# A graph kernel's self loops, its exact rows for large counts, and the places of its weight pieces

### Which function is being tuned?

```python
x = x + L0_gnn(layernorm(x))      # W (1024x1024) built from edge weights at [src, dst]; x @ W.T + bias
x = x + L0_ffn(layernorm(x))      # mixture of 8 experts, top 2
# L1_gnn, with row, col = the edges and one more self loop for each of the 1250 nodes:
h = layernorm(x) @ W.T + b
deg = zeros(1250).at[row].add(1.0);  norm = deg[row]**-0.5 * deg[col]**-0.5
x = x + segment_sum(norm[:, None] * h[col], row)
# L1_ffn: w1 (4096x1024), w2 (1024x4096) rounded to -1, 0, 1 times a scale; activations to 8 bits
x = x + L1_ffn(layernorm(x))
```

### What was edited?

The counts start with ones on the diagonal: once at_h is cleared, ScalarE copies the unit matrix to its ten diagonal blocks. The four unit-matrix products of each sum tile go, and so does the 1.0 added to the degree. The 20 matmuls for large counts move: the first eight lie in the linear layer's product 4, two in each of the products 5 to 9, and two in sum tile 0, all in banks 6 and 7. The pieces shift by two: pieces 0 and 1 are transposed in the linear layer's last product, sum tile 0 has 2 to 8, seven follow in each tile, tile 8 has 58 to 63, and tile 9 has none. VectorE makes four pieces ahead of the sum (it was two, and four more just after the linear layer), and ScalarE makes fsgn three pieces ahead of its copies (it was two). The order of two early loads changes, and the sum read of tile 8 comes after the first quantisation.

```diff
@@ -347,6 +347,7 @@
         s_zero = sem("s_zero")
         s_nat = sem("s_nat")
         s_nil = sem("s_nil")
+        s_loops = sem("s_loops")
         s_edge = sem("s_edge")
         s_off = sem("s_off")
         s_flag = sem("s_flag")
@@ -506,7 +507,7 @@
 
         def pieces_of(i):
 
-            return range(7 * i, min(7 * i + 7, 64))
+            return range(2 + 7 * i, min(9 + 7 * i, 64))
 
         def pairs(eng, body, n=NT, peeled=2):
 
@@ -704,12 +705,17 @@
             sp.wait_ge(s_mix, 2 * NT)
             for n in range(3, NF - 1):
                 ternary_rows(n)
+
+            def next_rows(n):
+                sp.wait_ge(s_fq, 4 + n - NF + 1)
+                ternary_rows(n)
+
+            for n in range(NF, NF + 2):
+                next_rows(n)
             sp.wait_ge(s_mmread, 2 + R_LIN1 + NT)
-            for n in range(NF - 1, 64):
-
-                if n >= NF:
-                    sp.wait_ge(s_fq, 4 + n - NF + 1)
-                ternary_rows(n)
+            ternary_rows(NF - 1)
+            for n in range(NF + 2, 64):
+                next_rows(n)
 
 
             res = out[0:(NT - 1) * P, :].rearrange("(t p) d -> t p d", p=P)
@@ -774,7 +780,7 @@
             g.iota(nat_h[:, :, P + 1], [[P, 3]], base=0, channel_multiplier=1, **ok).then_inc(s_iota, 1)
             g.iota(w_at[:, :, :], [[WIN, 2], [WIN * P, 2]], base=0, channel_multiplier=WIN, **ok).then_inc(s_iota, 1)
             g.memset(zero[:, :], 0.0).then_inc(s_nil, 1)
-            g.memset(at_h[:, :, :].rearrange("p t c -> p (t c)").bitcast(F32), 0.0).then_inc(s_zero, 1)
+            g.memset(at_h[:, :, :].rearrange("p t c -> p (t c)").bitcast(F32), 0.0).then_inc(s_nil, 1)
             g.iota(iota_f[:, :], [[1, CAPW]], base=0, channel_multiplier=0, **ok).then_inc(s_iota, 1)
             g.memset(ones16[:, :], 1.0).then_inc(s_iota, 1)
             g.iota(iota_j[:, :, :], [[1, P], [0, SLOTS]], base=0, channel_multiplier=0, **ok).then_inc(s_iota, 1)
@@ -988,7 +994,8 @@
                               skip_group_check=True)
                 last.then_inc(s_piece, 1)
 
-            pe.wait_ge(s_zero, 4)
+            pe.wait_ge(s_zero, 3)
+            pe.wait_ge(s_loops, 1)
             pe.wait_ge(s_rows, 1)
             with pe.Fori(0, pe.value_load(rounds_i[0:1, 0:1], min_val=1, max_val=FINAL)) as r:
                 tables(r, 0)
@@ -1034,6 +1041,27 @@
                     pe.wait_ge(s_xth, turned(n) + 1)
                     pe.wait_ge(s_xtl, turned(n) + 1)
 
+            def weight_piece(n):
+
+
+                pe.wait_ge(s_fq, 4 + n + 1)
+                pe.wait_ge(s_fc, n + 1)
+                packed = fq[:, n % 2, :].bitcast(F16)
+                for k in range(KD // 2):
+                    last = tr(bank16(4 + n % 4)[:, k * P:(k + 1) * P], packed[:, k * P:(k + 1) * P], id16[:, :])
+                last.then_inc(s_ft, 1)
+
+            def moved_rows(k):
+
+                if k == 0:
+                    pe.wait_ge(s_atfix, 2)
+                pe.wait_ge(s_hsh, k + 1)
+                for h in range(2):
+                    last = mm(ps[LAST - 2:LAST - 2 + SEL, 6 + h, :], sel[:, k, :], hs_h[:, k, h * 512:(h + 1) * 512],
+                              start=(k == 0), stop=(k == NT - 1))
+                if k == NT - 1:
+                    last.then_inc(s_hsc, 1)
+
             def product(n, u, rh, rl):
 
 
@@ -1042,6 +1070,12 @@
                 for k in range(KD):
                     if k == 3 and n not in (R_LIN1 - 1, R_LIN1 + NT - 1) and not by_transfer(n + 1):
                         transposes(n + 1, 1 - u)
+                    if n == R_LIN1 + 4 and k >= 4:
+                        moved_rows(k - 4)
+                    if n > R_LIN1 + 4 and k == 4:
+                        moved_rows(n - R_LIN1 - 1)
+                    if n == R_LIN1 + NT - 1 and k in (2, 5):
+                        weight_piece(k // 5)
                     if k == KD - 1 and n < R_LIN1:
                         logits_of(n, u)
                     for a, (lhs, rhs) in enumerate(((xth, rh), (xth, rl), (xtl, rh))):
@@ -1202,47 +1236,30 @@
             normalised(R_LIN1, lambda i, u: product(R_LIN1 + i, u, gwt_h, gwt_l))
 
 
-            pe.wait_ge(s_atfix, 2)
             pe.wait_ge(s_hsh, NT - 1)
             pe.wait_ge(s_hsl, 1 + NT - 1)
-
-            def weight_piece(n):
-
-
-                pe.wait_ge(s_fq, 4 + n + 1)
-                pe.wait_ge(s_fc, n + 1)
-                packed = fq[:, n % 2, :].bitcast(F16)
-                for k in range(KD // 2):
-                    last = tr(bank16(4 + n % 4)[:, k * P:(k + 1) * P], packed[:, k * P:(k + 1) * P], id16[:, :])
-                last.then_inc(s_ft, 1)
+            FIXED = 5
 
             for i in range(NT):
                 u = i % 2
 
                 pe.wait_ge(s_aggread, i + 1)
 
-                for a, rhs in enumerate((hs_h, hs_l)):
-                    for h in range(2):
-                        mm(ps[:, 2 * u + h, :], id16[:, :], rhs[:, i, h * 512:(h + 1) * 512], start=(a == 0), stop=False)
                 todo = list(pieces_of(i))
                 for b in range(NT):
-                    if i == 0 and b == NT - 1:
-                        pe.wait_ge(s_hsh, NT)
-                        for h in range(2):
-                            for k in range(NT):
-                                last = mm(ps[LAST - 2:LAST - 2 + SEL, 2 + h, :], sel[:, k, :], hs_h[:, k, h * 512:(h + 1) * 512],
-                                          start=(k == 0), stop=(k == NT - 1))
-                        last.then_inc(s_hsc, 1)
-                        weight_piece(todo.pop(0))
+                    if i == 0 and b == 4:
+                        moved_rows(NT - 1)
+                    if i == 0 and b == FIXED:
                         pe.wait_ge(s_hsfix, 2)
                     for a, rhs in enumerate((hs_h, hs_l)):
                         for h in range(2):
                             last = mm(ps[:, 2 * u + h, :], at_h[:, b, i * P:(i + 1) * P], rhs[:, b, h * 512:(h + 1) * 512],
-                                      start=False, stop=(b == NT - 1 and a == 1))
-                    if todo and b >= 3 and (i > 0 or b < NT - 1):
+                                      start=(b == 0 and a == 0), stop=(b == NT - 1 and a == 1))
+                    if todo and b >= (FIXED if i == 0 else 3):
                         weight_piece(todo.pop(0))
-                assert not todo
                 last.then_inc(s_agg, 1)
+                for n in todo:
+                    weight_piece(n)
 
             def ffn_in(i, u, first=False):
 
@@ -1372,7 +1389,11 @@
                 cp(old[:, :, :].rearrange("p t d -> p (t d)").bitcast(F32), zero[:, 0:1].to_broadcast([P, KD * D // 2]),
                    ACT.Copy).then_inc(s_zero, 1)
 
-            act.wait_ge(s_iota, 4)
+            act.wait_ge(s_nil, 2)
+            act.wait_ge(s_iota, 7)
+            for t in range(NT):
+                last = cp(at_h[:, t, t * P:(t + 1) * P], id16[:, :], ACT.Copy)
+            last.then_inc(s_loops, 1)
             act.wait_ge(s_rows, 1)
             with act.Fori(0, act.value_load(rounds_i[0:1, 0:1], min_val=1, max_val=FINAL)) as r:
                 act.wait_ge(s_idx, r + 1)
@@ -1530,9 +1551,9 @@
 
             def h_high(i, u):
 
-                if i == NT - 1:
+                if i >= NT - 2:
                     act.wait_ge(s_swh, 1)
-                    for n in range(2):
+                    for n in range(2 * (i - NT + 2), 2 * (i - NT + 2) + 2):
                         upper_sign(n)
                 act.wait_ge(s_mmread, 2 + R_LIN1 + i + 1)
                 flat = hs_h[:, :, :].rearrange("p t d -> p (t d)")
@@ -1558,8 +1579,8 @@
 
             act.wait_ge(s_mm, 1 + R_LIN1 + NT)
             for n in range(64):
-                if n + 2 < 64:
-                    upper_sign(n + 2)
+                if 4 <= n + 3 < 64:
+                    upper_sign(n + 3)
                 if n == 32:
                     act.wait_ge(s_hsl, 1 + NT)
                 act.wait_ge(s_ft, 2 + n + 1)
@@ -2160,7 +2181,7 @@
                 split_low(0, q)
 
             dve.wait_ge(s_deg, 1)
-            v.tensor_scalar(dinv[:, 1, :], ps[:, 3, 0:NT], 1.0, None, ALU.add).then_inc(s_degp, 1)
+            v.tensor_copy(dinv[:, 1, :], ps[:, 3, 0:NT]).then_inc(s_degp, 1)
             dve.wait_ge(s_dinv, 1)
             v.tensor_scalar(dinv[:, 1, :], dinv[:, 0, :], SH, None, ALU.mult).then_inc(s_dinv2, 1)
             v.tensor_scalar(dinv[:, 2, :], dinv[:, 0, :], 1.0 / SH, None, ALU.mult).then_inc(s_dinv2, 1)
@@ -2236,23 +2257,20 @@
                     mixed(i + 3, 1)
                     mixed_statistics(i + 3)
 
-                if i == NT - 1:
-                    weight_piece(0)
-                    weight_piece(1)
+                if i >= NT - 2:
+                    for n in range(2 * (i - NT + 2), 2 * (i - NT + 2) + 2):
+                        weight_piece(n)
 
                 dve.wait_ge(s_hsl, i + 1)
                 dve.wait_ge(s_mm, 1 + R_LIN1 + i + 1)
```

(22 more changed lines are left out.)

### What does the profiler show before the change?

One profiled execution on the slowest core, in us unless ns is written; L12 is line 12 of the kernel. 1 busy time (PEld: TensorE's weight loads), 2 busy tenths in 40 slices (PEclk: granted clock), 3 DMA queues, 4 the chain that ended last, 5 costly groups with the idle time before them and its releaser, 6 DMA issues.

```text
span 1101.2 us, 17362 instructions
## 1 busy us (share of the span) xinstructions
PE 988.2 (90%) x6766; PEld 541.9 (49%) x6766; DVE 743.5 (68%) x1042; ACT 459.4 (42%) x559; POOL 130.8 (12%) x140
## 2 busy tenths in 40 slices
PE   0799769998499999999869899899989999999997
PEld 0688635554466666665534344344434444444443
DVE  7999668886655656668688654799967655555540
ACT  3388635561344444444522114588823111111121
POOL 6200033321211111000142200011100000000000
PEclk9998879999599999999979999899999999999999
DMA  4657505652677767764537864588610555554530
GB/s 130 217 193 252 171 4 205 248 196 93 233 260 266 264 246 258 262 232 141 191 126 198 165 164 159 192 287 285 231 39 20 125 114 114 113 114 113 114 90 34
DMA packets 166031, 188.90 MB, mean 172 GB/s; under 512 B 126505, under 2 KB 126827, under 8 KB 161871
## 3 DMA queue, kind: packets, MB, share of 16 engines
q1 hardware_dynamic: 159567, 165.47, 48.3%
q0 software_dynamic: 6400, 22.55, 6.6%
HBM read 137.98 MB, written 35.33 MB: 157 GB/s over the span
## 4 chain that ended last, share of the span: by engine, by line
PE 73%; DVE 11%; issue 5%; ACT 5%; DMA 5%; another core or an unknown queue 0%; DVEq 0%; POOL 0%; SPq 0%; ACTq 0%; POOLq 0%
PE ps L1049 18%; PE ps L1257 13%; PE ps L1286 13%; PE ps L1155 8%; PE ps L1171 6%; PE ps L1240 3%; ACT fsgn L1546 2%; PE ps L1112 2%; DVE w1l L2042 1%; DMA xt<-xt_d 1%; DVE fq L2204 1%; DMA eo_d<-eo 1%; PE ps L944 1%; PE ps L962 1%; PE ps L971 1%
## 5 line engine op out<-in xcount | busy, mean ns | idle before, releaser
L1257 PE MATMUL ps<-w1q,xqt 128*128 128x512 fp8e4 x640 | 141.3, 382 | 4.9 <-DVE x L2261 4.9
L1286 PE MATMUL ps<-w2q,hqt 128*128 128x512 fp8e4 x640 | 140.8, 379 | 1.4 <-DVE out_t L2319 1.4
L1585 ACT ACTIVATE hf<-ps,fs 128x512 f32<-128x512 f32 x80 | 54.9, 687 | 183.2 <-PE ps L1257 183.2
L2300 DVE TENSOR_REDUCE hm<-hf 128x1 f32<-128x512 f32 x80 | 54.2, 685 | 78.3 <-ACT hf L1585 78.3
L1257 PEld LDWEIGHTS ps<-w1q,xqt 128*128 128x128 f16 x640 | 62.8, 98 | 81.2 <-issue 7.2
L1286 PEld LDWEIGHTS ps<-w2q,hqt 128*128 128x128 f16 x640 | 62.2, 98 | 75.8 <-DVE out_t L2319 1.9
L1049 PE MATMUL ps<-wt_h,xt 128*128 128x512 f16 x320 | 87.2, 386 | 2.9 <-issue 2.9
L1049 PE MATMUL ps<-gwt_h,xt 128*128 128x512 f16 x320 | 85.3, 388 | 4.9 <-DMA xt<-xt_d 4.0
L1155 PE MATMUL ps<-xdh,w1h 128*128 128x314 f16 x256 | 77.0, 301 | 3.7 <-DVE w1l L2042 2.7
L1155 PE MATMUL ps<-xdh,w1l 128*128 128x314 f16 x256 | 76.4, 298 | 0.0
L1155 PE MATMUL ps<-xdl,w1h 128*128 128x314 f16 x256 | 76.2, 298 | 0.0
(11 more groups left out here) (316 smaller groups left out, 1931.8 us busy)
## 6 DMA issues: line engine op xcount, KB each, us to landing
abs_in<-in_L_ffn_w SPq DMA_DIRECT2D x32, 1024.0 KB, 6.4
wstage<-in_L_ffn_w SPq DMA_DIRECT2D x32, 1024.0 KB, 8.5
fnat_b<-in_L_ffn_w SPq DMA_DIRECT2D x28, 512.0 KB, 5.0
fnat_a<-in_L_ffn_w SPq DMA_DIRECT2D x27, 512.0 KB, 5.2
eo_d<-eo SPq DMA_DIRECT2D x16, 512.0 KB, 2.9
hq_d<-hq SPq DMA_DIRECT2D x8, 1024.0 KB, 6.3
xs_d<-xs_all SPq DMA_DIRECT2D x10, 512.0 KB, 2.9
bias_b<-in_L_ffn_w SPq DMA_DIRECT2D x9, 512.0 KB, 5.7
```

The costliest lines, as they stand in the source:

```text
L1257: last = mm(ps[:, n % 4, :], xqt[:, u, k, :], w1q[:, k // 2, n * 512:(n + 1) * 512, k % 2], start=(k == 0), stop=(k == KD - 1))
L1286: last = mm(ps[:, 4 + h, :], hqt[:, u, k, :], w2q[:, k // 2, h * 512:(h + 1) * 512, k % 2], start=(k == 0), stop=(k == KF - 1))
L1585: cp(hf[:, i % 2, n * 512:(n + 1) * 512], ps[:, n % 4, :], ACT.Gelu, scale=fs[:, i % 2, 3:4]).then_inc(s_ge, 1)
L2300: last = v.tensor_reduce(hm[:, u, n:n + 1], hf[:, u, n * 512:(n + 1) * 512], AX.X, ALU.max, apply_absolute_value=True)
```

### How fast was the old version?

| what | value |
|---|---|
| time, median of 3 runs (lowest to highest) | 1093.35 us (1091.12 to 1095.05) |
| the profiled execution's own time | 1102.93 us |
| its span | 1101.2 us |
| mean granted TensorE clock | 0.956 |
| TensorE matmuls busy | 988.2 us, 90% |
| VectorE busy | 743.5 us, 68% |
| ScalarE busy | 459.4 us, 42% |
| idle of TensorE before the graph layer's linear products that a transfer ended | 4.0 us |
| loads of weight pieces, from issue to landing | 5.0 to 5.2 us |

### Did it help?

Run time went down by 1.5%.

The changed kernel takes 1075.92 us (median of 4 runs, 1074.12 to 1077.6), the kernel before 1094.2 us beside it (4 runs, 1091.12 to 1095.26): 18.3 us less, a ratio of 0.9845 with an interval of 0.9814 to 0.9876.

The account below looks back on a forecast made before the run. The prediction took VectorE to set the sum tiles' pace once TensorE was relieved. Savings of 5 and 2 (tiles), 5 (start) and 6 (end) make 18 us, less 2 for loads: 1077.5 us forecast, range 1072 to 1085.

Parts of the forecast that it names:

- Tiles 1 to 7: Sum tiles: dropping four matmuls frees 0.86 us of TensorE each, VectorE sets 11.7 us; saves 5 us, tile 1 2 more.
- The start: Linear layer and tile 0: eight moved matmuls fill a transfer wait, layer 2.8 us longer, tile 0 12.7 us; saves 5.
- The end: Tile 8 to last layer: 10.3 us of quantising and transfers stay but lie under tile 9; saves 6 us.
- The ten diagonal copies: Copies of the unit matrix fall where ScalarE and TensorE idle, and cost nothing.
- The 2 us taken off for loads: Deducted from the summed saving of 18 us, because the loads' DMA share is 0.78 already.
- The feared 1097 us: Weight pieces: fsgn one further ahead; loads landing in 8.5 us instead of 5.2 make pieces 2.1 us; slower had chance 0.02.

### Why was the prediction right, and where its account was wrong?

The forecast was 1077.5 us and the time is 1075.92. The size is right; the cause given for the sum tiles was not. That was luck in part: the change also held the longer lead of fsgn, and it gave what the forecast had put down to the unit products.

**Main cause.** Of the 18.3 us, about half comes from ScalarE making fsgn, the signs of a weight piece, which VectorE needs for fq, three pieces ahead of its copies instead of two. That alone took 9.7 us off the kernel before (1094.07 to 1084.34 us), and taking it back alone cost the changed kernel 8.7 us. Most of the other half is the end of the sum, where no piece is left for the last tile: between the kernel before with fsgn three ahead and the changed kernel lie 8.4 us, and their traces differ by 5.7 us from the read of tile 7 to the last layer and by 1.9 us in that layer. Ones on the diagonal in place of the unit-matrix products are worth 1.6 us by the medians and 2.0 by the stages, which is hardly clear of the runs' spread. VectorE's pieces ahead of the sum, the order of the two early loads and the later read of tile 8 were not tried alone.

**Tiles 1 to 7: the size right, the reason wrong.** The step was that dropping four unit products frees 0.86 us of TensorE a tile, and that VectorE then sets the pace at 11.6 to 11.7 us. The tiles do take 11.56 us instead of 12.55, on VectorE's chain, and save 5.9 us in six tiles (5 were forecast for tiles 2 to 7). Tile 1 took 12.2 us instead of 14.4 (2 us less were forecast). But with the unit products put back alone the six take 11.62 us each, and with fsgn two pieces ahead and no unit products 12.4. The failed step is the one that let VectorE run at its own pace as soon as TensorE was relieved: it summed the work of each engine, and did not follow what VectorE waited for. The trace of before had it: VectorE's idle time ahead of fq was ended by ScalarE's fsgn 28 times (6.8 us in all), as two fq of VectorE's timeline show,

```profile
  ACT fsgn L1546: 6.8, 28
  PE ps L1216: 3.6, 2
...
735.74 1.28 DVE L2204 SCALAR_TENSOR_TENSOR fq<-fnat_b,sw,fsgn 128x1024 fp8e4<-128x1024 f32 x1 [0.24 <-ACT fsgn L1546]
737.26 1.29 DVE L2204 SCALAR_TENSOR_TENSOR fq<-fnat_b,sw,fsgn 128x1024 fp8e4<-128x1024 f32 x1 [0.24 <-ACT fsgn L1546]
```

and in the changed kernel once, for 0.2 us. These two fq start 1.52 us apart, where fq that find their fsgn made start 1.2 us apart (three in 3.67 us, of 1.28 each). The loss is 0.33 us each time; three a tile, as in this tile, make the 0.99 us between 12.55 and 11.56, and 28 make some 9 us by this estimate. The lead of fsgn stood in the forecast only as a danger for the loads.

ScalarE was the least busy of the three in the middle sum tiles of the kernel before: 86% of the time, against 94% for TensorE and 92% for VectorE. The Trainium skill (Perfetto Trace Analysis, Optimization Strategy) advises to look for the gaps of the limiting engine and for what each one waits on. The trace agrees with that: the gaps of 0.24 us on VectorE that fsgn ended name the cause, and the busy shares do not.

**The start: a wrong premise that cancelled.** The step was that eight of the twenty matmuls for large counts, moved out of tile 0 into the linear layer, fall into 4.0 us in which TensorE waits for a transfer, that this layer gets 2.8 us longer, and that tile 0 takes 12.7 us. That wait stands in the trace of before alone; none of the seven others has it. The place of these matmuls is worth nothing: with them back in tile 0 the kernel took 1076.12 us against 1075.92, the linear layer 4.7 us shorter and the sum 4.0 longer. Tile 0 took 13.5 us (671.1 to 684.6) instead of 20.9, with a wait of 0.8 for the repaired rows. The stretch from the linear layer's start to the read of tile 1 shrank by 9.8 us, but 6.4 of these are the unusually long linear layer in that one trace of before (113.3 us, against 106.9 with the same work there and fsgn three ahead): the 4.0 us of waiting, about 1.4 us by a granted clock of 0.92 in the 17.7 us behind it, and about 0.9 us by a lower clock at its start (0.82 against 0.89 in the first 12.7 us), the last two worked out from the windows. Against those 106.9 us the changed kernel's linear layer, 113.6 us, is 6.7 us longer and not 2.8. In the kernel before with fsgn three ahead the stretch from the layer's start to the read of tile 1 was as short as in the changed one (140.9 and 141.3 us), without the moved rows and without the two early pieces.

**The end: right.** The step was that the 10.3 us from the last piece's transposes to the last layer stay, but lie under tile 9. They are 10.3 us still (776.5 to 786.8), TensorE idles only 0.58 of them, and the end got 6.0 us shorter, as forecast. With the last piece alone back in tile 9 the last layer starts 4.1 us later. One term was missing: TensorE's idle time there also cost clock. With 4.8 us idle ahead of the last layer its first 3.4 us ran at a granted clock of 0.50 (1.2 GHz), its first 19 us at 0.91, and it took 1.7 us more. The Trainium skill (TensorE: Matmul & The Clock Gate, HAM oscillation) says that a long enough wait makes the next matmuls start at the slow clock; the trace agrees, with 0.50 right behind such a gap and 1.00 in the changed kernel without it.

**Copies and loads.** The ten diagonal copies took 2.1 us at 9.7 us, and ScalarE then still waited 4.1 us for VectorE: they cost nothing, as forecast. The 2 us taken off for loads were not needed: DMA share 0.91 and 321 GB/s in the six tiles, loads landing in 4.9 to 6.1 us (the medians of the three kinds of buffer), and nothing on the chain of the sum waited for one. The feared 1097 us, by loads landing too late for the longer lead of fsgn, did not come about.

### What carries over to other kernels?

Where several engines are each nearly full, don't take the pace from the busiest one's sum of work: follow the loop, and look at what ends the small repeated gaps. A producer one item further ahead can be worth more than work removed. And give the last stretch of a stage no item whose follow-up chain is long; the gain is the chain, and the clock that TensorE keeps.

A wait seen in one trace should not be spent as a gain before a second trace shows it.

### What did the runs show of the hardware?

The stages ahead of the linear layer ended anywhere between 553.9 and 562.3 us in eight traces, with the same work but for 2.1 us of copies. Behind 4.8 us of idle time TensorE's granted clock was 0.50 in the first 3.4 us of work and 1.00 after it (with the last piece in tile 9). Two matmuls of 24 output rows cost 0.53 us between the linear layer's products, but 0.44 us in a row of twenty (20 in 4.43 us); why the scattered ones are dearer was not tried.
